# A state-space layer and a recurrent layer, 256 steps: three bf16 parts on the whole array against float32 products in four column tiles

## The edit

The whole kernel is replaced. Weights and x come transposed and packed from the host; x is also given a second time in shifted copies, four shifts of 32 features stacked to 128 partitions. TensorE loops over one block of 16 steps in fixed buffers (`Fori` over 16 blocks, all of its code in one lap). Every matmul is float32 and takes 32 columns of weights, so that four of them fill 128 output partitions as four column tiles. A step's two halves are finished, and their tanh taken, one after the other. Eight taps of each block of the loop are two groups of four matmuls with diagonal weights on the shifted copies; the other eight stay on VectorE. GpSimd adds `h` to the residual, and the output is stored transposed and put right on the host. The core of the diff:

```diff
-                parts = [[v.bitcast(BF16)[:, 1::2] for v in h],
-                         [h_rest[:, s % 2, k, :].bitcast(BF16)[:, 1::2] for k in range(HALVES)],
-                         [h_last[:, s % 2, k, :] for k in range(HALVES)]]
-                ready = [h_ready, rest_ready, last_ready]
-                for p in range(3):
-                    pe.wait_ge(ready[p], c.count(STEPS, s + 1))
-                    n = 3 if s and p < 2 else 2
-                    for m in range(HALVES):
-                        for k in range(HALVES):
-                            for a in range(3 - p):
-                                last = nc.tensor.matmul(copies(c, m, s, n),
-                                                        Wh_parts[:, a, k, m * P:(m + 1) * P],
-                                                        parts[p][k].unsqueeze(1).broadcast_to([P, n, B]),
...
+            def conv_group(to, src, k, g):
+                first = CHUNK * (1 - g)
+                for q in range(TILES):
+                    last = nc.tensor.matmul(to[q * Q:(q + 1) * Q], diag[:, g, k * TILES + q, :],
+                                            src[:, k, q, :, first:first + JCOLS],
+                                            start=g == 0, stop=g == 1, skip_group_check=True)
...
+            def project(f, k):
+                for c in range(TILES):
+                    at = f * N + c % 2 * Q
+                    last = nc.tensor.matmul(z_ps[c * Q:(c + 1) * Q, f * P:(f + 1) * P].rearrange("p (b t) -> p t b", b=BH),
+                                            Wps_sb[:, k, at:at + Q], conv[:, k, c // 2, :].rearrange("p (t b) -> p t b", b=BH),
+                                            start=k == 0, stop=k == 1, skip_group_check=True)
...
+            def outputs(m):
+                to = x1_ps.rearrange("p (m j n) -> p m j n", m=2, j=2)
+                for j in range(2):
+                    for c in range(TILES):
+                        at = m * P + c * Q
+                        last = nc.tensor.matmul(to[c * Q:(c + 1) * Q, m, j, :], Wo_sb[:, j, at:at + Q],
+                                                y[:, :, :].rearrange("p t b -> p (t b)"),
+                                                start=True, stop=True, skip_group_check=True)
...
+            def drive(part, i):
+                m, k = i // 2, i % 2
+                for q in range(TILES):
+                    at = m * P + q * Q
+                    nc.tensor.matmul(rec_ps[part][m][q * Q:(q + 1) * Q, 0:HCOLS], Wx_sb[:, k, at:at + Q],
+                                     x1[:, part, k, :], start=False, stop=False, skip_group_check=True)
+
+            def step(s, m, k):
+                to = rec_ps[s // 8][m][:, 0:HCOLS].rearrange("p (j t b) -> p j t b", j=2, t=8)[:, :, s % 8, :]
+                before = h[:, k, (s - 1) % STEPS, :].rearrange("p (j b) -> p j b", j=2)
+                for q in range(TILES):
+                    at = m * P + q * Q
+                    last = nc.tensor.matmul(to[q * Q:(q + 1) * Q], Wh_sb[:, k, at:at + Q], before,
+                                            start=False, stop=k == 1, skip_group_check=True)
+                if k == 1:
+                    last.then_inc(mm_ready[m], 1)
...
+            with pe.Fori(0, BLOCKS) as n:
+                for s in range(STEPS):
...
+                    pe.wait_ge(h_ready[0], n * 16 + (s + 1))
+                    step(s, 0, 0)
+                    pe.wait_ge(h_ready[1], n * 16 + (s + 1))
+                    step(s, 0, 1)
+                    step(s, 1, 0)
+                    step(s, 1, 1)
+
+                    if s < 4:
+                        conv_group(conv_ps[s // 2], slots4, s // 2, s % 2)
+                    if s == 4:
+                        pe.wait_ge(prefilled[1], n * 16 + 16)
+                        pe.wait_ge(x1_ready, n * 16 + 16)
+                        drive(1, 0)
+                    if s == 5:
+                        drive(1, 1)
+                        drive(1, 2)
+                    if s == 6:
+                        drive(1, 3)
...
+                    if s == 7:
+                        inputs(x_now[:, :, :, :], 0)
+                        inputs(x_now[:, :, :, :], 1)
+                    if s == 8:
+                        pe.wait_ge(y_ready, n * 16 + 32)
+                        outputs(0)
+                    if s == 9:
+                        outputs(1)
+                    if s == 10:
+                        pe.wait_ge(conv_ready[0], n * 16 + 48)
+                        project(0, 0)
+                        pe.wait_ge(conv_ready[1], n * 16 + 48)
+                    if s == 11:
+                        project(0, 1)
+                        project(1, 0)
+                    if s == 12:
+                        project(1, 1)
...
+                    if s == 13:
+                        drive(0, 0)
+                        drive(0, 1)
+                    if s == 14:
+                        drive(0, 2)
+                        drive(0, 3)
...
+            def step(n, s, m):
+                act.wait_ge(mm_ready[m], STEPS * n + s + 1)
+                src = rec_ps[s // 8][m][:, 0:HCOLS].rearrange("p (j t b) -> p j t b", j=2, t=8)[:, :, s % 8, :]
+                nc.scalar.activation(h[:, m, s, :].rearrange("p (j b) -> p j b", j=2), src, ACT.Tanh).then_inc(h_ready[m], 1)
...
-            def state_parts(g, h, q):
-                rest = h_rest[:, q, :, :]
-                nc.vector.tensor_tensor(rest, h, h.bitcast(BF16)[:, :, 1::2], ALU.subtract).then_inc(rest_ready, 1)
-                nc.vector.tensor_tensor(h_last[:, q, :, :], rest, rest.bitcast(BF16)[:, :, 1::2],
-                                        ALU.subtract).then_inc(last_ready, 1)
```

More of the change, by code:

```diff
@@ L29, with vector_taps, build @@
          (-1.2038626670837402, 0.11630015820264816), (0.5237411260604858, 0.29748833179473877)]
[L32 to L81, removed]
+P = 128
+B, T, D, N, TAPS = 16, 256, 256, 64, 16
+Q = 32
+TILES = P // Q
+BH = B // 2
+STEPS = 16
+BLOCKS = T // STEPS
+HALVES = 2 * BLOCKS
+COLS = STEPS * B
+HCOLS = COLS // 2
+JCOLS = STEPS * BH
+GROUPS = [4, 3] + [2] * (BLOCKS - 2)
+EARLY = 2
+CHUNK = 4 * BH
+CHUNKS = STEPS // 4
+SLOT = JCOLS + CHUNK
+OUT_RING = 4
+V_TAPS, V_W4, V_BP, V_BS, V_LOGS, V_BO, V_B, V_CONVB, V_COLS = 0, 32, 64, 66, 67, 69, 71, 73, 75
+WPS = 2 * N + N
+TAPS_AT = (8, 9, 10, 11, 11, 12, 13, 13, 14, 15), (0, 1, 3, 4, 6, 7)
+TAPS_AT_FIRST = (0, 0, 1, 1, 2, 3, 3, 4, 4, 5, 6, 6, 7, 7)
+AHEAD = 2
+def vector_taps(n):
+    return [(s, h) for s in range(4 * GROUPS[n], TAPS) for h in range(2)]
+def build(nc, xb, x4, x4_first, vec, Wo, Wxh, out):
     ctx = ExitStack()
@@ L89, in sem @@
             return ctx.enter_context(nc.semaphore(name))
[L91 to L115, removed]
+        params = sb("params", [P, V_COLS + 2 * WPS])
+        Wps_sb = params[:, V_COLS:].rearrange("p (k n) -> p k n", k=2)
+        Wo_sb = sb("Wo_sb", [P, 2, D])
+        Wxh_sb = sb("Wxh_sb", [P, 2, 2, D])
+        Wx_sb, Wh_sb = Wxh_sb[:, 0, :, :], Wxh_sb[:, 1, :, :]
+        ident = sb("ident", [P, Q])
+        diag = sb("diag", [P, 4, 2 * TILES, Q])
+        zeros = sb("zeros", [P, P])
+        b_cols = sb("b_cols", [P, 2, HCOLS])
+        shifts = sb("shifts", [P, len(LOG1P)])
         warm = sb("warm", [P, len(LOG1P)])
@@ L134, in build @@
[L134 to L144, removed]
@@ L151, in build @@
[L151 to L155, removed]
+        banks = [psum[:, q * BANK:(q + 1) * BANK] for q in range(8)]
+        rec_ps = [banks[0:2], banks[2:4]]
+        conv_ps = [bank[:, 0:COLS].rearrange("p (j n) -> p j n", j=2) for bank in banks[4:6]]
@@ L156, in build @@
+        z_ps, x1_ps = banks[6:8]
+        params_in, Wo_in, Wxh_in = [sem("in_" + n) for n in ("params", "Wo", "Wxh")]
+        x_in = [sem(f"x_in{n}") for n in range(BLOCKS)]
+        x_now_in = sem("x_now_in")
+        early_in = [[sem(f"early_in{n}{k}") for k in range(2)] for n in range(EARLY)]
+        third_in = [sem(f"third_in{k}") for k in range(2)]
+        slot_in = [sem(f"slot_in{k}") for k in range(2)]
+        stored = [sem(f"stored{r}") for r in range(OUT_RING)]
         cleared = sem("cleared")
+        warmed = sem("warmed")
@@ L181, in build @@
-        proj_ready = sem("proj_ready")
+        Wo_zeroed = sem("Wo_zeroed")
+        diag_ready = sem("diag_ready")
+        b_ready = sem("b_ready")
+        bp_ps_ready = sem("bp_ps_ready")
+        bp_ready = sem("bp_ready")
+        logs_act = sem("logs_act")
+        consts = sem("consts")
+        conv_summed = [sem(f"conv_summed{k}") for k in range(2)]
+        conv_read = [sem(f"conv_read{k}") for k in range(2)]
+        conv_step = [sem(f"conv_step{k}") for k in range(2)]
+        conv_ready = [sem(f"conv_ready{k}") for k in range(2)]
@@ L208, in build @@
[L208 to L225, removed]
@@ new lines, in _ @@
+            load_early(0, 0)
+            load_x(0)
+            load_x(1)
+            load_early(1, 0)
+            load_early(1, 1)
+            load_third(0)
```

(192 more changed lines are left out.)

919 lines of the change are left out of this document (349 added, 570 removed).

## The computation

```python
conv = conv_b + sum(x_pad[:, k:k + L, :] * conv_w[k, 0] for k in range(16))
proj = conv @ Wp + bp
B_t, C_t = softplus(proj[..., :64]), tanh(proj[..., 64:])
u = x @ Ws + bs
decay = 1.0 - softplus(dt_log) * softplus(A_log); dt = softplus(dt_log)
state = decay * state + dt * B_t * u          # 256 steps
x = x + (C_t * state) @ Wo + bo
xW = x @ Wx + b
h = tanh(h @ Wh + xW[:, t])                   # 256 steps, h starts as cond
x = x + hs
```

## The kernel as it stood

| | us |
|---|---|
| median of 3 runs | 397.79 (396.92 to 398.85) |
| span of the profiled execution | 395.5 |
| TensorE matmuls busy | 335.2 (85%) |
| TensorE weight loads busy | 267.6 (68%) |
| VectorE busy | 336.8 (85%) |
| ScalarE busy | 227.4 (57%) |
| GpSimd busy | 171.0 (43%) |

### One profiled run, no edit

One profiled execution on the slowest core, in us unless ns is written; L12 is line 12 of the kernel. 1 busy time (PEld: TensorE's weight loads), 2 busy tenths in 40 slices (PEclk: granted clock), 3 DMA queues, 4 the chain that ended last, 5 costly groups with the idle time before them and its releaser, 6 DMA issues.

```text
span 395.5 us, 17578 instructions
## 1 busy us (share of the span) xinstructions
PE 335.2 (85%) x6819; PEld 267.6 (68%) x6819; DVE 336.8 (85%) x989; ACT 227.4 (57%) x749; POOL 171.0 (43%) x220
## 2 busy tenths in 40 slices
PE   3859899898898968989898986989889898999975
PEld 2646677676776746767686764767667676788774
DVE  3999999999899986999999896899999989895533
ACT  2673757466674744747476673666757466643311
POOL 6665434454645443444464642445454454600000
PEclk9996999999999998999999997999999999999998
DMA  5500002011020100101011020110201010000001
GB/s 146 174 2 2 4 3 69 16 33 52 16 61 27 56 18 19 59 27 56 17 42 44 15 70 7 39 48 15 61 25 56 16 43 16 17 15 17 17 17 41
DMA packets 14541, 14.61 MB, mean 37 GB/s; under 512 B 1313, under 2 KB 14450, under 8 KB 14450
## 3 DMA queue, kind: packets, MB, share of 16 engines
q1 hardware_dynamic: 9904, 9.19, 7.6%
q10 hardware_dynamic: 4354, 4.20, 3.8%
q0 software_dynamic: 192, 0.00, 0.0%
HBM read 9.20 MB, written 4.19 MB: 34 GB/s over the span
## 4 chain that ended last, share of the span: by engine, by line
DVE 44%; PE 25%; issue 19%; ACT 9%; DVEq 1%; DMA 1%; SPq 0%; ACTq 0%
PE psum L662 16%; DVE conv L811 16%; DVE h_rest L858 15%; DVE conv L793 3%; PE psum L595 3%; ACT hT L514 3%; DVE out_rows L870 2%; DVE h_last L860 2%; DVE yT L848 2%; ACT z_relu L444 2%; PE psum L623 2%; DVE state L838 1%; PE psum L617 1%; ACT products L410 1%; PE psum L610 1%
## 5 line engine op out<-in xcount | busy, mean ns | idle before, releaser
L321 POOL TENSOR_TENSOR pool_conv<-pool_conv,products 128x256 f32<-128x256 f32 x200 | 160.6, 803 | 168.7 <-ACT products L410 160.7
L662 PEld LDWEIGHTS psum<-hT,Wh_parts 128*128 128x128 bf16 x3072 | 100.1, 97 | 56.6 <-ACT hT L514 44.9
L514 ACT ACTIVATE hT<-psum 128x32 f32<-128x32 f32 x256 | 50.0, 195 | 150.1 <-PE psum L662 147.5
L662 PE MATMUL psum<-hT,Wh_parts 128*128 128x48 bf16 (+1 forms) x3072 | 121.0, 184 | 10.5 <-issue 6.2
L811 DVE SCALAR_TENSOR_TENSOR conv<-xT,columns,conv 128x256 f32<-128x256 f32 x208 | 121.4, 589 | 0.8 <-issue 0.6
L662 PE MATMUL psum<-h_rest,Wh_parts 128*128 128x48 bf16 (+1 forms) x2048 | 94.1, 184 | 27.4 <-DVE h_rest L858 26.0
L858 DVE TENSOR_TENSOR h_rest<-hT 128x32 f32<-128x32 f32 x257 | 83.8, 326 | 37.4 <-ACT hT L514 35.0
L410 ACT ACTIVATE products<-xT,columns 128x256 f32<-128x256 f32 x200 | 98.5, 502 | 2.4 <-POOL pool_conv L321 1.0
L662 PEld LDWEIGHTS psum<-h_rest,Wh_parts 128*128 128x128 bf16 x2048 | 69.3, 96 | 40.1 <-DVE h_rest L858 36.7
L662 PE MATMUL psum<-h_last,Wh_parts 128*128 128x32 bf16 x1024 | 66.7, 179 | 6.1 <-DVE h_last L860 6.1
L860 DVE TENSOR_TENSOR h_last<-h_rest 128x32 bf16<-128x32 f32 x257 | 59.6, 232 | 8.8
(11 more groups left out here) (76 smaller groups left out, 264.6 us busy)
## 6 DMA issues: line engine op xcount, KB each, us to landing
x_rows<-in_x SPq DMA_DIRECT2D x32, 128.0 KB
x_again<-in_x SPq DMA_DIRECT2D x32, 128.0 KB
out_dram<-out_rows ACTq DMA_DIRECT2D x32, 128.0 KB
Wh_sb<-in_Wh SPq DMA_DIRECT2D x1, 256.0 KB, 4.8
Wx_sb<-in_Wx SPq DMA_DIRECT2D x1, 256.0 KB, 4.6
Wp_sb<-in_Wp SPq DMA_DIRECT2D x1, 128.0 KB, 4.5
Ws_sb<-in_Ws SPq DMA_DIRECT2D x1, 64.0 KB, 4.5
Wo_bo<-in_Wo SPq DMA_DIRECT2D x1, 64.0 KB, 4.3
```

The costliest lines, as they stand in the source:

```text
L321: ins = pool.tensor_tensor(acc, acc, products[:, product_slot(c, h, k), :], ALU.add)
L514: nc.scalar.activation(hT[:, c.slot, :, cols], rec_ps[c.pair][:, :, cols], ACT.Tanh).then_inc(h_ready, 1)
L662: last = nc.tensor.matmul(copies(c, m, s, n), Wh_parts[:, a, k, m * P:(m + 1) * P], parts[p][k].unsqueeze(1).broadcast_to([P, n, B]), star ...
```

## Measured

New time over old: 0.568, so faster.

The kernel after takes 225.91 us (225.46 to 226.34), the kernel before 397.74 us (396.92 to 398.85): a ratio of 0.568, interval 0.566 to 0.569.

What follows compares the result with a forecast made beforehand. The prediction took the chain of 256 recurrence steps as the bound: about 1.10 us each (0.80 bare, some 0.30 side work), 282 us, plus 30 set-up and 5 end, sum 317. It predicted 318 us, range 275 to 385.

Steps and rivals of the forecast that it cites:

- The bare step: In the recurrence chain, a step without other work in the way: about 0.80 us forecast, against 1.05 before.
- the set-up: Before the first step: more bytes but fewer operations in series, 30 us forecast.
- the 24 passes behind the second half's tanh: In each step, 24 of 32 float32 passes: 0.78 us one by one, 0.50 to 0.55 with part overlap.
- overlap in part: In a step's matmuls, the four column tiles run partly at once: 0.50 to 0.55 us instead of 0.78.
- The step that failed: TensorE's remaining work, 0.37 us a step, only partly hidden by the tanh gap: some 0.30 us added a step.
- The floor by VectorE: VectorE's load per block, 16 taps at 589 ns and 4 us of other work: at least 0.84 us a step.
- The way to the other side: Column tiles on TensorE hardly overlap: some 2.3 us a step, 620 us in all; slower by over 0.5% given 0.11.
- The step of 2.3 us: With hardly overlapping tiles: 24 us of side work, 0.78 of products and 0.27 of handoffs make some 2.3 us a step.
- the end: After the last step, the last addition and store: 5 us forecast.

## Afterwards

### Why the prediction was right in its direction and far too high

**The main cause.** A step fell from 1.40 to 0.738 us. Two things make that up. The bare step, tanh to tanh with nothing in its way, fell from 1.05 to 0.72 us; and the 0.35 us that other work on TensorE, ScalarE and VectorE had added to it fell to about 0.02, which is the turn of the loop: one step in 16 takes 0.27 us more. Over 256 steps this is 170 us; the set-up gave 8 us more (31 to 23.4) and the first lap of TensorE's loop (a lap is one block of 16 steps) took 9 back.

**Why the bare step is 0.72 us.** The prediction had 0.80: 0.50 to 0.55 for the 24 passes behind the second half's tanh, 0.21 for a tanh and 0.06 for handoffs. Four column tiles at once issue all 32 passes in 0.28 us. With every matmul of a step in one tile 31 passes took 1.15 us and the kernel 382.23; with the step on the whole array 8 passes took about 1.0 us at full clock. So the forecast "overlap in part" was nearly full overlap. Nor do all 24 passes lie on the chain: the first half's tanh starts behind 8 of them, and the two tanhs follow each other in 0.34 us, under which the other 16 run (0.12 to 0.14 us, where the tanhs start 0.16 apart). With one tanh behind all 16 matmuls a step took 0.86 us and the kernel 255.98. So 0.72 us is 0.34 for two tanhs and 0.38 from the end of the second to the next first, for the 8 passes, the time to their result and the handoffs. The prediction had 0.21 and 0.56 to 0.61 in these places. That its sum was off by only 0.08 us a step, some 21 us in all, is in part luck: the tanhs were put too low and the matmuls too high.

**The step that failed.** It was that the side work of TensorE (all its matmuls that are not of a step) would cost 0.30 us a step, since the time in which TensorE waits for a tanh would hide only part of it. Its size was right: 0.37 us a step was forecast, and the passes of a lap come to 0.36 (32 passes of 55 ns and 144 of 28 ns, over 16 steps). But of 0.72 us the step's own passes hold TensorE for 0.28, so that 0.44 are free, and the side fits; the heaviest groups, 0.44 and 0.45 us, just fill it. A step took about 0.72 us with 0.29 or 0.45 us of side behind it, and 0.72 with nearly none while the clock was up. Passes worth 10.7 us more cost 1.6 us; passes worth 14 us fewer gave back 0.3 us. Against the 0.30 forecast stands only the 0.02 of the loop's turn: 0.28 us a step, 71 us of the 92 missed. I had added TensorE's queue to the chain of a step where the longer of the two alone counts.

**The floor by VectorE** of 0.84 us a step was wrong as well: a tap took 493 ns there in place of 589, and the rest of its work some 2.7 us a lap in place of 4. VectorE is busy for 73% of the span, but for some 10.5 us of each lap with taps, 0.66 a step, so it stands just below the chain. With half the columns in its middle taps the kernel took 227.97 us, no less.

**The way to the other side**, tiles that hardly overlap, did not come; with the side matmuls forced into one tile the kernel took 464.94 us. So that the side fits is itself due to the tiles. (The step of 2.3 us given for that case does not follow from its terms, which add up to 2.55 if nothing of the side is hidden.)

**What was not foreseen.** The first lap took 20.6 us and the others 11.81, because TensorE waits for code that it runs for the first time: with the loop written out the kernel took 371.31 us, with waits of 1.1 to 2 us to its end and 89 packets on the DMA queue of instructions in place of 8. The loop over one block, which the prediction passed over, is worth 145 us against the same code unrolled. The set-up (30 forecast, 23.4 measured) and the end (5 and 3.5) were each too high. Together: 93 us too much in the steps, 8 in set-up and end, 9 too little in the first lap, which makes the 92.

**What one part alone does.** The new step put into the kernel before, all else kept, took 412.42 us: TensorE's granted clock was 0.629 on the mean and a step took 1.67 us in a stretch at half (18 steps in 30 us). With filler matmuls behind each step the clock stayed at 0.974 and the time was 372.72 us. So the faster step did not pay by itself. In the new kernel it comes with side work beside which the clock stays up and which fits beside the chain, and with a loop whose code is new only in its first lap. How much each of these gives in the old kernel was not measured one by one.

### What to carry to other kernels

Add up the chain of a recurrence and the load of each engine separately, and take the longer: here, work that fitted into an engine's free time within a step cost nothing, though that engine was 90% busy. For small matmuls in a chain, cut the output into column tiles and hand it over in halves, and look at the granted clock before crediting any saving: here a lighter TensorE was a slower one. Keep the code of a long repetition in a loop, and look for waits in its first lap.

### What the runs showed of the hardware that was not expected

- Taking matmuls away made the kernel slower: with nearly all side work gone the granted clock fell to 0.50 and the kernel took 245.85 us against 225.91. With the step on the whole array it fell too, though TensorE was busy without a gap.
- 32 float32 passes of 32 columns of weights in four tiles issue in 0.28 us, 9 ns each; in one tile they take 36 to 37 ns; on the whole array, with 128 columns of weights, about 125 ns.
- New code cost TensorE waits of 0.7 to 2 us about every 4 us, in the first lap and, with the loop written out, throughout; the loop paid for them once, and then some 0.27 us for each turn.
- ScalarE starts an instruction 0.08 us behind a tanh that shows 184 ns, whether a second tanh on the same input or another operation; the two tanhs of a step are 0.16 us apart.
